# Half of the probability tiles turned by VectorE and DRAM instead of TensorE

**Trace summary.** The page is one execution under the profiler, slowest core; times in us unless marked ns, Lnnn a source line. Parts: engine busy times, 40 slices in busy tenths (PEclk is TensorE's granted clock), DMA queues, the critical chain, the costliest instruction groups (busy, mean ns, idle before and its releaser), DMA issues.

```text
span 680.2 us, 22670 instructions
## 1 busy us (share of the span) xinstructions
PE 588.6 (87%) x9948; PEld 362.8 (53%) x9948; DVE 460.3 (68%) x1007; ACT 351.8 (52%) x802; POOL 372.5 (55%) x366
## 2 busy tenths in 40 slices
PE   5614969939779999999999899999999999999737
PEld 2201424334456656576665667656666776655615
DVE  1799864365778765777776677877677787666263
ACT  3853573313465554556655465565646665555040
POOL 4691380032676766656668565577766666555030
PEclk9777899969999999999999999999999999999977
DMA  7032000000001111000011100101110000000001
GB/s 175 0 91 97 1 4 0 0 1 0 1 1 35 33 47 36 2 5 24 12 49 34 34 3 4 33 18 34 39 28 3 4 3 2 3 3 2 4 0 62
DMA packets 6209, 15.80 MB, mean 23 GB/s; under 512 B 1002, under 2 KB 1064, under 8 KB 5856
## 3 DMA queue, kind: packets, MB, share of 16 engines
q1 hardware_dynamic: 5664, 14.18, 6.7%
q0 software_dynamic: 448, 0.17, 0.6%
HBM read 12.48 MB, written 1.90 MB: 21 GB/s over the span
## 4 chain that ended last, share of the span: by engine, by line
PE 80%; DVE 12%; ACT 4%; issue 3%; DMA 1%; SPq 0%; DVEq 0%
PE ps L552 17%; PE ps L537 13%; PE ps L505 10%; PE ps L593 9%; PE ps L576 7%; PE ps L406 2%; PE ps L602 2%; PE ps L609 2%; PE ps L391 2%; PE ps L423 2%; PE ps L455 2%; PE ps L394 2%; PE ps L460 2%; PE ps L456 2%; DVE QVK L849 1%
## 5 line engine op out<-in xcount | busy, mean ns | idle before, releaser
L371 POOL TENSOR_TENSOR PROB<-PROB,inv_sum 128x512 f32<-128x512 f32 x256 | 262.0, 1040 | 163.0 <-DVE inv_sum L1046 163.0
L795 ACT ACTIVATE PROB<-ps,neg_max 128x512 f32<-128x512 f32 x256 | 174.4, 684 | 92.4 <-DVE neg_max L1042 92.3
L1042 DVE TENSOR_REDUCE neg_max<-ps 128x1 f32<-128x512 f32 x256 | 172.8, 678 | 5.3 <-PE ps L537 3.8
L1052 DVE COPY PT<-ps 128x512 f32<-128x512 f32 x128 | 88.5, 691 | 87.4 <-PE ps L552 84.8
L552 PE MATMUL ps<-ident,PROB 128*128 128x128 f32 x1024 | 139.9, 279 | 3.8 <-DVE PT L1052 1.4
L552 PEld LDWEIGHTS ps<-ident,PROB 128*128 128x128 f32 x1024 | 110.7, 141 | 56.8 <-POOL PROB L371 30.0
L802 ACT ACTIVATE PT<-ps 128x512 f32<-128x512 f32 x128 | 76.0, 594 | 102.6 <-PE ps L552 101.6
L537 PE MATMUL ps<-RK,QR 64*32 64x512 f32 (+11 forms) x2048 | 97.5, 485 | 0.0
L537 PEld LDWEIGHTS ps<-RK,QR 64*32 64x32 f32 x2048 | 31.3, 106 | 56.6 <-issue 53.0
L576 PE MATMUL ps<-PT,RV 128*32 128x64 f32 x3328 | 54.4, 220 | 7.1 <-issue 4.6
L1046 DVE RECIPROCAL inv_sum<-row_sum 128x1 f32<-128x1 f32 x256 | 40.3, 157 | 29.3 <-ACT PROB L795 29.3
(11 more groups left out here) (178 smaller groups left out, 622.0 us busy)
## 6 DMA issues: line engine op xcount, KB each, us to landing
XN<-q_all SPq DMA_DIRECT2D x48, 128.0 KB
RV<-relv_all SPq DMA_DIRECT2D x1, 2560.0 KB, 13.1
WL<-weights_in SPq DMA_DIRECT2D x1, 1060.0 KB, 11.3
X<-x_in SPq DMA_DIRECT2D x4, 256.0 KB, 4.0
out<-X SPq DMA_DIRECT2D x4, 256.0 KB, 2.5
q_all<-QB SPq DMA_DIRECT2D x3, 256.0 KB, 2.0
W<-weights_in SPq DMA_DIRECT2D x1, 708.5 KB, 12.8
RK<-relk_all SPq DMA_DIRECT2D x2, 256.0 KB
```

Of the source, the lines that this page charges most:

```text
L371: pool.tensor_tensor(prob, prob, inv_sum[:, n % 2, r:r + 1].to_broadcast([P, SEQ]), ALU.mult).then_inc(S["norm"], 1)
L795: act.activation(PROB[:, n % 2, r, :], ps[:, bank_of(n, r), :], ACT.Exp, bias=neg_max[:, n % 2, r:r + 1], accum_out=row_sum[:, n % 2, r:r ...
L1042: dve.tensor_reduce(neg_max[:, n % 2, r:r + 1], ps[:, bank_of(n, r), :], AX_X, ALU.max, negate=True).then_inc(S["max"], 1)
L1052: dve.tensor_copy(PT[:, t // 2 % SLOTS, :, r, P * (t % 2):P * (t % 2 + 1)], ps[:, 2 * PAIRS[n % 3][2] + r % 2, :].rearrange("p (c q) -> p ...
```

**Starting point.**

| | before |
|---|---|
| time, median of 3 runs | 677.09 us (676.44 to 680.24) |
| the profiled execution | 682.11 us, its span 680.2 us |
| PE busy | 588.6 us (87%) |
| VectorE (DVE) busy | 460.3 us (68%) |
| ScalarE (ACT) busy | 351.8 us (52%) |
| GpSimd (POOL) busy | 372.5 us (55%) |
| DMA, mean over the span | 23 GB/s, 15.80 MB |
| chain that ended last | PE 80%, DVE 12%, ACT 4% of the span |

**Task.**

```python
B, L, D = x.shape
H, dk = (NUM_HEADS, D_K)          # 16, 8
...
scores = jnp.einsum('bhld,bhrd->bhlr', Q, K) * scale
scores = scores + jnp.einsum('bhld,lrd->bhlr', Q, rel_k)
attn = jax.nn.softmax(scores, axis=-1)
out = jnp.einsum('bhlr,bhrd->bhld', attn, V)
out = out + jnp.einsum('bhlr,lrd->bhld', attn, rel_v)
out = out.transpose(0, 2, 1, 3).reshape(B, L, D)
return out @ Wo.T + bo
```

**Modification.** Groups 0 and 1 are still turned by TensorE, and ScalarE now copies both. Groups 2 and 3 take another way: VectorE transposes each `PROB` tile in blocks of 32x32 into `TD`, one DMA writes `TD` (512 KB a step) to the DRAM tensor `hop` in runs of 1 KB, and four DMAs read it back into `PT` (128 KB each, runs of 1 KB) so that the 32-row bands land on the partitions where they belong. `PT` has a new layout for it. The reciprocals are taken for two groups at a time. `values`, `gather` and the projection of the next sequence (`next_piece`) sit at other places in TensorE's order, `gather` is cut in two halves, `ORM` holds half as much, and `VC` only the chunks that are read. The copies of the queries (`query_copies`) are issued between the write and the reads of a step, on the same queue.

```diff
@@ -162,21 +165,23 @@
         head_sum = early("head_sum", [P, D])
         first.close()
 
-        PT = sb("PT", [P, SLOTS, NCHUNK, NROW, 2 * P])
+        PT = sb("PT", [P, SLOTS, 2, NROW, NROW, NCHUNK, QUAD])
...
         PROB = sb("PROB", [P, 2, NROW, SEQ])
         OVS = sb("OVS", [P, ROUNDS * BLOCK])
-        ORM = sb("ORM", [P, NH, BLOCK])
...
         KC = sb("KC", [P, 2, SEQ])
         VP = sb("VP", [P, 2, NCHUNK, NH, HD])
-        VC = sb("VC", [P, 2, NCHUNK, NH, HD])
+        VC = sb("VC", [P, 2, NCHUNK - FARC, NH, HD])
         ps = ctx.enter_context(nc.psum_tensor("ps", [P, 8, SEQ], F32))
 
...
@@ -234,21 +239,51 @@
             sp.dma_start(RV[:, :], bass.AP(tensor=relv_all.tensor, offset=0,
                                            ap=[[HD, P], [1, NVDIST * HD]])).then_inc(S["rv_in"], 16)
 
-            for b in range(1, NB):
+            def query_out(b):
                 sp.wait_ge(S["proj_out"], len(PIECES) * b + 1)
                 if b > 1:
                     sp.wait_ge(S["qs_in"], 2 * 16 * MASKS * (b - 1))
                 sp.dma_start(q_all, QB[:, :]).then_inc(S["q_out"], 16)
-                sp.wait_ge(S["q_out"], 16 * b)
-                for m in range(MASKS):
-                    k, i = m // HPR, m % HPR
-                    if b > 1 or m:
-                        sp.wait_ge(S["qr"], MASKS * (b - 1) + m)
-                    for u in range(2):
-                        head = HPR * (2 * k + u) + i
-                        sp.dma_start(XN[PAIR * u:PAIR * (u + 1), 0, :],
-                                     bass.AP(tensor=q_all.tensor, offset=head * HD * SEQ, ap=[[0, GQ], [SEQ, HD], [1, SEQ]]))\
-                            .then_inc(S["qs_in"], 16)
+
+            def query_copies(b, m):
+                k, i = m // HPR, m % HPR
+                if m == 0:
+                    sp.wait_ge(S["q_out"], 16 * b)
+                if b > 1 or m:
+                    sp.wait_ge(S["qr"], MASKS * (b - 1) + m)
+                for u in range(2):
+                    head = HPR * (2 * k + u) + i
+                    sp.dma_start(XN[PAIR * u:PAIR * (u + 1), 0, :],
+                                 bass.AP(tensor=q_all.tensor, offset=head * HD * SEQ, ap=[[0, GQ], [SEQ, HD], [1, SEQ]]))\
+                        .then_inc(S["qs_in"], 16)
+
+            def write(t):
+
+                sp.wait_ge(S["spun"], 2 * (t + 1))
+                if t > 1:
+                    sp.wait_ge(S["moved_odd" if t % 2 else "moved_even"], 16 * MOVES * (t // 2))
+                sp.dma_start(bass.AP(tensor=hop.tensor, offset=t % 2 * NROW * P * HOP, ap=[[HOP, P], [P * HOP, NROW], [1, HOP]]),
+                             TD[:, t % 2, :, :, :, :].rearrange("p a r c q -> p a (r c q)")).then_inc(S["written"], 16)
+
+            def read(t):
+
+                p = t // 2
+                sp.wait_ge(S["written"], 16 * (t + 1))
+                if p >= SLOTS:
+                    sp.wait_ge(S["ov"], ROUNDS * ((p - SLOTS) // 2 + 1))
+                for g in range(NROW):
+                    sp.dma_start(PT[:, p % SLOTS, t % 2, g, 2:NROW, :, :],
+                                 bass.AP(tensor=hop.tensor, offset=(t % 2 * NROW * P + QUAD * g) * HOP, ap=[[P * HOP, NROW], [HOP, QUAD], [1, HOP]]))\
+                        .then_inc(S["moved_odd" if t % 2 else "moved_even"], 16)
+
+            for t in range(STEPS):
+                b, m = t // NSTEP + 1, t % NSTEP - FIRST_MASK + 1
+                write(t)
+                if b < NB and m == -1:
+                    query_out(b)
+                if b < NB and 0 <= m < MASKS:
+                    query_copies(b, m)
+                read(t)
 
             for b in range(NB):
                 sp.wait_ge(S["moe"], 4 + b + 1)
...
-            pool.tensor_tensor(VC[:, 0, :, :, :], VP[:, 0, :, :, :], seen(relv_last[:, :], [[0, NCHUNK], [0, NH], [1, HD]]),
+            pool.tensor_tensor(VC[:, 0, :, :, :], VP[:, 0, FARC:NCHUNK, :, :], seen(relv_last[:, :], [[0, NCHUNK - FARC], [0, NH], [1, HD]]),
                                ALU.add).then_inc(S["finished"], 1)
             for n in range(STEPS):
...
@@ -516,9 +551,9 @@
                 for r in range(NROW):
                     if n:
                         if r == 0:
-                            pe.wait_ge(S["pt_act"], 2 * (n - 1)) if n > 1 else None
+                            pe.wait_ge(S["pt_act"], 2 * n - 3) if n > 1 else None
                         elif r == 1:
-                            pe.wait_ge(S["pt_dve"], 2 * (n - 1)) if n > 1 else None
+                            pe.wait_ge(S["pt_act"], 2 * n - 2) if n > 1 else None
                         else:
                             pe.wait_ge(S["prob"], NROW * (n - 1) + r - 1)
                     if far < SEQ:
@@ -543,10 +578,7 @@
 
                 t = n - 1
                 pe.wait_ge(S["norm"], NROW * t + r + 1)
-                if r < 2:
-                    pe.wait_ge(S["prob"], NROW * t + r + 3)
-                else:
-                    pe.wait_ge(S["pt_act" if r == 2 else "pt_dve"], 2 * t + 1)
+                pe.wait_ge(S["prob"], NROW * t + r + 3)
                 to = 2 * PAIRS[n % 3][2] + r % 2
                 for c in range(NCHUNK):
                     m = pe.transpose(ps[:, to, c * P:(c + 1) * P], PROB[:, t % 2, r, c * P:(c + 1) * P], ident[:, :])
@@ -561,11 +593,11 @@
                 i, h = t % NSTEP, t // 2
                 near = near_chunks(h)
                 pe.wait_ge(S["pt_act"], 2 * (t + 1))
-                pe.wait_ge(S["pt_dve"], 2 * (t + 1))
+                pe.wait_ge(S["moved_odd" if t % 2 else "moved_even"], 16 * MOVES * (h + 1))
                 if t % 2 == 0 and h:
                     pe.wait_ge(S["orm"], P // QUAD * h)
...
@@ -574,8 +606,8 @@
                             y0 = c * P - l0 - (RQ - 1) + SEQ - 1
                             at = (2 * (t % 2) + s) * RGROUP
                             m = pe.matmul(ps[QUAD * j:QUAD * (j + 1), 7, at:at + RGROUP], RV[:, y0 * HD:(y0 + RQ) * HD],
-                                          seen(PT[:, h % SLOTS, c, 0, 0:1], [[2 * P, NROW], [GQ, HPR], [1, RQ]],
-                                               offset=P * (t % 2) + RQ * w_ + (QUAD - GQ) * (w_ // 2)),
+                                          seen(PT[:, h % SLOTS, t % 2, w_ // 2, 0, c, 0:1], [[NCHUNK * QUAD, NROW], [GQ, HPR], [1, RQ]],
+                                               offset=RQ * (w_ % 2)),
                                           start=(c == 0), stop=(c == near - 1))
                 m.then_inc(S["or_"], 1)
 
...
+                if r == 0:
+                    pe.wait_ge(S["pt_act"], 8 * (k + 1))
+                    if k:
+                        pe.wait_ge(S["xo"], k)
                 for c in range(NCHUNK):
                     for j in range(P // QUAD):
-                        v = VP if c < near else VC
-                        m = pe.matmul(ps[QUAD * j:QUAD * j + HD, 6, r * BLOCK:(r + 1) * BLOCK], v[:, par, c, HPR * r + j, :],
-                                      seen(PT[:, one, c, r, 0:1], [[apart, 2], [QUAD, 2 * NROW], [1, GQ]], offset=GQ * j),
+                        v = VP[:, par, c, HPR * r + j, :] if c < near else VC[:, par, c - FARC, HPR * r + j, :]
+                        m = pe.matmul(ps[QUAD * j:QUAD * j + HD, 6, r * BLOCK:(r + 1) * BLOCK], v,
+                                      seen(PT[:, one, 0, 0, r, c, 0:1], [[apart, 2], [NROW * NCHUNK * QUAD, 2 * NROW], [1, GQ]], offset=GQ * j),
                                       start=(r == 0 and c == 0), stop=False, skip_group_check=True)
                 m.then_inc(S["ov"], 1)
...
-            def gather(k):
-
-                pe.wait_ge(S["orm"], 2 * P // QUAD * (k + 1))
+            def gather(k, half):
+
+                pe.wait_ge(S["orm"], P // QUAD * (2 * k + half + 1))
                 for j in range(P // QUAD):
-                    m = pe.matmul(ps[QUAD * j:QUAD * j + HD, 6, 0:ROUNDS * BLOCK], GATHER[:, :],
-                                  seen(ORM[:, j, :], [[HPR * BLOCK, ROUNDS], [1, BLOCK]]), start=False, stop=True, skip_group_check=True)
+                    m = pe.matmul(ps[QUAD * j:QUAD * j + HD, 6, :].rearrange("p (r q) -> p r q", r=ROUNDS)[:, :, HALF * half:HALF * (half + 1)],
+                                  GATHER[:, :], seen(ORM[:, j, :], [[HPR * HALF, ROUNDS], [1, HALF]]), start=False, stop=(half == 1),
+                                  skip_group_check=True)
                 m.then_inc(S["acc"], 1)
 
             def output(k):
@@ -644,29 +679,25 @@
                     turn(n, 0)
                     turn(n, 1)
                 if phase == 1 and k >= 0:
+                    values(k, 0)
+                    gather(k, 0)
+                    values(k, 1)
+                elif phase == 2 and k >= 0:
                     relative_values(4 * k + 2)
                     relative_values(4 * k + 3)
-                elif phase == 2 and k >= 0:
-                    values(k, 1)
-                elif phase == 3 and k >= 0:
```

(146 more changed lines are left out.)

4 lines of the change are left out of this document (1 added, 3 removed).

**Forecast.** The prediction took TensorE as the limit, at 6.15 us a step and 607 us for the launch, then added 17 us for query copies and 8 us for other stalls: 632 us, range 608 to 700 us.

**Effect.** The edit cost 25.4% of the run time.

The changed kernel takes 851.35 us (median of 4 runs, 850.76 to 853.27) where the one before takes 677.42 us beside it: a ratio of 1.2545, 95% interval 1.2494 to 1.2596. The change makes the kernel 174 us slower. The profiled execution took 853.27 us, its span is 851.5 us. The first and the last write to `hop` lie 63 steps apart, at 187.7 and 794.6 us, so a step takes 9.63 us; it took 7.24 before.

The account below looks back on a forecast made before the run.

Parts of the forecast that it names:

- TensorE sets the pace: Attention steps: TensorE loses half of 139.9 us of transposes, 70 us or 1.09 a step, leaving 6.15 us a step.
- VectorE's block transposes take as long as the copies: Per step VectorE swaps two 691 ns copies for equally long block transposes and saves two of four 157 ns reciprocals.
- The step moves 1 MB at 300 GB/s: New DRAM path: 24 GB/s at a share of 0.08 scales to 300 GB/s; write 1.7 us, four reads as long.
- The write lands in 2.9 us: Each step's write to DRAM was put at 2.9 us to landing, judged from 2.0 us for 256 KB.
- The sum for a round: Serial write, landing, four read issues: 0.6 + 2.9 + 4 x 0.57 = 5.8 us a step, just under the pace.
- The query copies: In 24 steps another 256 KB comes between and GpSimd waits for it: 0.7 us each, 17 us.
- other stalls: Steps in which the order of VectorE or of the queue stalls TensorE: 8 us.
- the two terms: The 17 us for query copies and the 8 us for stalls of TensorE, added to 607 us.
- The strongest way to a slower kernel: 1 KB packets cost as much as 2 KB ones: write and reads about 3.5 us each, round 8.2, launch near 735.

**Why the prediction was wrong.**

The main cause: each of the four reads a step makes from DRAM has a source pattern with an outermost count of 4 and is carried by 4 of the 16 DMA engines, and the next write, which the queue waits for, is held up behind them. With the same bytes, DMAs and order, and only the sources written as 128 rows in a row (so that other rows are read), the kernel took 628.56 us in place of 851.35. With the same 128 rows listed with an outermost count of 8 it took 713.89 us. The DMA share while reads were served was 0.22 to 0.32 with a count of 4 and 0.51 to 0.54 with a count of 8, at 47 ns for a packet of 1 KB in both.

- *TensorE sets the pace, and half of its transposes are worth 70 us, so it alone would allow 607 us.* Right. With all but 16 KB of each transfer left out the kernel took 604.49 us, with TensorE busy 119 of 120 us in mid-attention and 69.5 us less over the launch than before.
- *VectorE's block transposes take as long as the copies, two reciprocals go, ScalarE and GpSimd keep theirs.* Right: 703 ns for a transpose against 691 for the copy, 152 ns for a reciprocal of two groups. None of these engines held the kernel: together they are 12% of the chain of waits.
- *The step moves 1 MB at 300 GB/s, so the write takes 1.7 us and the reads as long.* This step failed. The rate was scaled from the DMA share of other transfers as if the new ones would use all 16 engines. The write does, at 346 GB/s and a share of 1.02; where the reads are served the rows have 74 to 105 GB/s and a share of 0.22 to 0.32. By 47 ns a packet, the reads' 512 packets on four engines are about 6 us (an estimate) in place of 1.7.
- *The write lands in 2.9 us.* Right for the first, which landed in 2.9, and wrong for the rest, median 7.3: it queues behind the reads of the step before on their four engines. With the sources in one run the median was 3.5. The sum for a round, 0.6 + 2.9 + 4 x 0.57 = 5.8 us, became 9.63. Its form was right (landing plus four issues), except that it added 0.6 us for the write's issue, which is already in a landing counted from the issue's start. The landing term was off by 4.4 us, and over 64 steps that put a round that fitted just under TensorE's pace far above it.
- *The query copies cost 0.7 us in each of 24 steps, 17 us, and other stalls 8 us.* More than the copies took. GpSimd waited 123.9 us for them here, but off the path that the queue set: the 24 steps with copies took 9.69 us from write to write and the others 9.60, 2 us in all. With the sources in one run GpSimd waited 37.7 us, and the steps took 6.36 and 6.08 us, 7 us in all, not all of it due to the copies. That kernel's 628.56 us lie close to the predicted 632, and 24 us above the kernel with hardly any data, where 25 had been put down for the two terms. How those 24 us are made up wasn't measured, so this agreement doesn't confirm the terms and may in part be luck.
- *The strongest way to a slower kernel: 1 KB packets cost as much as 2 KB ones, a round of 8.2 us, 735 us.* Wrong mechanism. A 1 KB packet took about 47 ns, and the kernel with the sources in one run moved just such packets with TensorE busy 117 of 120 us. With 3.5 us for the write in place of 1.7 the sum above gives 7.6 us; what makes it 8.2 isn't said. That the price was nearer the truth than the forecast is luck.

What misled was the shape of the argument: issue cost, landing and bandwidth were each taken from transfers with other patterns. The source pattern of the reads stood in the diff.

The cause itself is shown by taking it away. How the other 2.1 us of a step (9.63 less an estimated 7.5 of service on four engines) fall on start, completion and the wait for the queue was not measured by itself, and no run kept four engines without a serial wait.

**What to carry to other kernels.**

Before costing a DMA by its bytes, look at the outermost count of both its patterns: the rearrangement that put a 4 in front ran on a quarter of the engines here. It also delays a wide DMA behind it on the same queue, since that one must wait on just these engines (7.3 us to landing in place of 3.5). The profile shows it in narrow windows as a DMA share near a round fraction while something waits for a landing: 0.22 to 0.32 with a count of 4, 0.51 to 0.54 with a count of 8. A low mean share (0.39 here) isn't a sign that transfers are cheap. Where a write, its landing and the reads back form a round per step, add it up beside the busiest engine's time: the step takes at least the longer of the two.

**What the runs showed that was not expected.**

- The busy time of TensorE hardly fell (588.6 to 587.0 us) though it had 512 transposes less, with its clock at half speed in parts: 0.843 over the span, against 0.954 before. With the sources in one run the same instructions were busy for 528.5 us at 0.939. A busy time has to be read with the clock beside it. It wasn't on the path here; of the chain TensorE had 17%.
- Issuing the reads later, with the next write waiting on their landing, was slower with either sources: 873.39 us against 851.35, and 669.29 against 628.56 with the sources in one run (one run each of the later reads).
- The issue itself changes with the pattern: a read took the queue 508 ns (median) in the change, 432 ns with a source of 128 rows in a run, and 567 ns with an outermost count of 8.
